# Softmax attention's end and the mixture's start: gate work in later slots, first expert products beside the last output's turnings

## The edit

First gate batch (group 0): its logits move from slot 61 (n = 7, p = 5) to slot 65 (n = 8, p = 1) on PE, with the DVE stages 5 and 6 on them going to n = 8, p = 1, ACT's exponential to n = 8, p = 2, and DVE's stages 7 to 15 to n = 8, p = 3. The turning of the resulting gates goes from slot 67 to the mixture of group 0, with ACT's copy of it. The turning of the gate input of group 2 goes from slot 69 to slot 72, with ACT's copy. After the slots, the products of group 0 for DVE with k = 0 stand between the last group's turning by token and its turning back, those with k = 1 behind the turning back, and the last output's projection behind the hidden layer of the second batch; on ACT the copy of the turned output comes before the gelu. The waits follow the moved operations.

```diff
@@ -507,7 +507,7 @@
                     normalised_t(n + 1, n + 2)
-                if p == 0 and n in (GROUPS - 1, GROUPS):
+                if p == 0 and n in (GROUPS - 1, GROUPS, GROUPS + 1):
                     gate_input(n - (GROUPS - 1))
@@ -525,7 +525,7 @@
                     ln_norm((n + 2) % GROUPS, n + 2, "xnT_ps" if n < GROUPS - 1 else "t2_ps", min(n + 2, GROUPS) if n < GROUPS - 1 else 1)
-                if p == 6 and n == GROUPS - 1:
+                if p == 2 and n == GROUPS:
                     gate_exp(0)
@@ -536,10 +536,7 @@
                 if n == GROUPS and p == 4:
-                    gates_by_expert(0)
                     ln_norm(2, LN2 + 2, "t2_ps", 2)
-                if n == GROUPS and p == 5:
-                    gate_input(2)
             raw_out(GROUPS - 1, 1)
@@ -567,6 +564,8 @@
                 scaled_products(g, 0)
+                if g == 0:
+                    gates_by_expert(0)
                 if g + 1 < GROUPS:
@@ -588,8 +587,8 @@
+            normalised_out(GROUPS - 1)
             gate_gelu(1)
-            normalised_out(GROUPS - 1)
             for g in range(GROUPS):
@@ -1098,10 +1097,11 @@
                     step(v.tensor_scalar_mul(tg[:, 2:3], tg[:, 2:3], 1 / (SCALE1 * SCALE1)))
+                if n == GROUPS and p == 1:
                     dve.wait_ge(S["moe_consts"], 1)
...
                         gate_stage(0, k)
-                if n == GROUPS and p == 1:
+                if n == GROUPS and p == 3:
                     for k in range(7, 16):
@@ -1352,7 +1352,7 @@
                 elif known(n, 3):
-                    pe.wait_ge(S["gt_ready"], 1)
+                    pe.wait_ge(S["o_tok"], GROUPS - 1)
                 else:
@@ -1375,7 +1375,7 @@
                     pe.wait_ge(S["moe_consts"], 1)
-                    pe.wait_ge(S["v_ready"], GROUPS)
+                    pe.wait_ge(S["x1_ready"], GROUPS - 2)
                 elif known(m, 2):
@@ -1390,7 +1390,7 @@
                 if known(m, 1):
-                    pe.wait_ge(S["m_T"], GROUPS)
+                    pe.wait_ge(S["hid_ready"], 2)
                 for j, n in enumerate(BATCHES[m]):
@@ -1520,10 +1520,11 @@
                     pe.wait_ge(S["hid_ready"], 1)
+                if n == GROUPS - 2:
                     pe.wait_ge(S["lmax"], 1)
-                if n == GROUPS - 2:
+                    pe.wait_ge(S["m_T"], GROUPS)
+                if n == GROUPS - 1:
                     pe.wait_ge(S["t2_ready"], 3)
-                if n == GROUPS - 1:
                     pe.wait_ge(S["o_tok"], n)
@@ -1572,14 +1573,8 @@
                     gate_hidden(0)
-                if p == 3 and n == GROUPS:
-                    transpose_gates(0)
-                if p == 5 and n == GROUPS:
-                    gate_transposes(2)
                 if p == 4 and n < GROUPS:
                     values(n)
-                if p == 5 and n == GROUPS - 1:
-                    gate_logits(0)
                 if p == 6 and 2 <= n:
@@ -1589,6 +1584,8 @@
                     project_out(n - 3)
+                if p == 1 and n == GROUPS:
+                    gate_logits(0)
                 if 9 + LEAD <= s:
@@ -1623,15 +1620,15 @@
             def mix_group(g):
-                pe.wait_ge(S["x_high"], g + 1)
-                pe.wait_ge(S["x_low"], g + 1)
-                for_vector(g, 0)
-                if g == 0:
-                    project_out(GROUPS - 1)
+                if g > 0:
+                    pe.wait_ge(S["x_high"], g + 1)
+                    pe.wait_ge(S["x_low"], g + 1)
+                    for_vector(g, 0)
                 for_scalar(g, 0)
-                if g % 2 == 1:
+                if g == 0 or g % 2 == 1:
                     transpose_gates(batch_of(g))
-                for_vector(g, 1)
+                if g > 0:
+                    for_vector(g, 1)
                 if g % 2 == 0:
@@ -1653,8 +1650,14 @@
             pe.wait_ge(S["pa_free"], GROUPS * 16)
+            pe.wait_ge(S["x_high"], 1)
+            pe.wait_ge(S["x_low"], 1)
+            for_vector(0, 0)
             out_by_feature(GROUPS - 1)
+            pe.wait_ge(S["e_exp"], GROUPS * 16)
+            for_vector(0, 1)
             gate_hidden(1)
+            project_out(GROUPS - 1)
             for g in range(GROUPS):
```

## The program it belongs to

```python
x = x + tanh(g_xattn[0]) * softmax_attention(layernorm(x), ctx)      # 16 heads of 8, causal
xf = layernorm(x)                                                    # mixture of experts, E = 20, K = 2
h = gelu(xf @ wg1 + bg1, approximate=False)
probs = softmax((h @ wg2 + bg2)[:, :E])
top_vals, top_idx = top_k(probs, K)
gates = zeros.at[token, top_idx].set(top_vals)
for We_e, be_e, g_e in experts:
    y = y + g_e[:, None] * (xf @ We_e + be_e)
x = x + tanh(g_ffn[0]) * y
x = x + tanh(g_xattn[1]) * linear_attention(layernorm(x), ctx)
x = x + tanh(g_ffn[1]) * binary_mlp(layernorm(x))
```

## The kernel as it stood

| | value |
|---|---|
| time, median of 3 runs | 611.06 us (609.25 to 613.27) |
| time of the profiled execution | 610.1 us |
| its span | 608.2 us |
| PE busy | 502.3 us, 83% |
| DVE busy | 471.0 us, 77% |
| ACT busy | 398.5 us, 66% |
| POOL busy | 350.0 us, 58% |
| mean granted PE clock | 0.923 |

### Profiler output for the unedited kernel

How to read it: one execution, slowest core, us unless ns; L and a number is a source line. 1 busy time by engine, 2 the same in 40 slices (tenths; PEclk the granted TensorE clock), 3 DMA queues, 4 the chain that set the end, 5 groups by cost and what they waited for, 6 DMA issues and landing times. The chain is left out here.

```text
span 608.2 us, 16527 instructions
## 1 busy us (share of the span) xinstructions
PE 502.3 (83%) x5874; PEld 288.7 (47%) x5874; DVE 471.0 (77%) x1283; ACT 398.5 (66%) x949; POOL 350.0 (58%) x508
## 2 busy tenths in 40 slices
PE   3778888888785888998989885877788767999996
PEld 1445555555562543443434333555555544555553
DVE  4577878888656739889797975899999988677663
ACT  3335787787858547897978775767666753565551
POOL 6754656666545718788887893677776763100100
PEclk9965999999966779999999986999999977999999
DMA  7365322333001000000000003333333200000001
GB/s 207 82 141 161 80 51 57 89 91 75 5 1 39 1 1 1 1 2 1 2 0 2 0 2 86 88 89 88 86 78 72 68 25 2 18 17 26 26 17 36
DMA packets 30301, 29.07 MB, mean 48 GB/s; under 512 B 4312, under 2 KB 26768, under 8 KB 30240
## 3 DMA queue, kind: packets, MB, share of 16 engines
q1 hardware_dynamic: 28272, 25.84, 16.9%
q0 software_dynamic: 1104, 2.23, 1.6%
q10 hardware_dynamic: 864, 0.20, 0.2%
HBM read 9.11 MB, written 2.10 MB: 18 GB/s over the span
## 5 line engine op out<-in xcount | busy, mean ns | idle before, releaser
L798 POOL TENSOR_SCALAR_AFFINE_SELECT Eq<-Eq 128x512 f32<-128x512 f32 x128 | 81.5, 660 | 69.9 <-ACT Eq L490 69.7
L490 ACT ACTIVATE Eq<-PB 128x512 f32<-128x512 f32 x128 | 69.6, 600 | 31.8 <-PE PB L1430 31.7
L723 POOL TENSOR_TENSOR rstd<-veps,halfneg 128x4 f32<-128x4 f32 x33 | 34.0, 1029 | 78.2 <-DVE veps L897 76.1
L984 DVE TENSOR_REDUCE rowmax<-PA 128x4 f32<-128x512 f32 x86 | 57.1, 685 | 24.7 <-PE PA L1421 14.6
L562 ACT ACTIVATE Eq<-PO,G 128x128 f32<-128x128 f32 x256 | 69.3, 394 | 8.2 <-PE PO L1601 8.2
L829 POOL TENSOR_TENSOR Eq<-Eq 128x512 f32<-128x512 f32 x48 | 59.9, 1272 | 7.0 <-ACT Eq L562 6.6
L369 ACT ACTIVATE xn<-X,shift,rstd 128x128 f32<-128x128 f32 (+1 forms) x132 | 54.3, 487 | 10.9 <-POOL shift L725 10.6
L1463 PE MATMUL PO<-Eq,Vpad 128*32 128x128 f32 x1024 | 48.4, 305 | 10.3 <-ACT Oraw L475 8.7
L1133 DVE SCALAR_TENSOR_TENSOR X<-PA,G,X 128x128 f32<-128x128 f32 x160 | 43.2, 341 | 10.1 <-PE PA L1601 9.9
L1133 DVE SCALAR_TENSOR_TENSOR X<-PB,G,X 128x128 f32<-128x128 f32 x160 | 43.0, 339 | 0.9 <-PE PB L1601 0.4
L984 DVE TENSOR_REDUCE rowmax<-PO 128x4 f32<-128x512 f32 x42 | 28.8, 685 | 10.7 <-PE PA L1421 10.6
(11 more groups left out here) (325 smaller groups left out, 1511.2 us busy)
## 6 DMA issues: line engine op xcount, KB each, us to landing
Kst<-KS SPq DMA_DIRECT2D x64, 128.0 KB, 2.7
Qst<-QS SPq DMA_DIRECT2D x64, 128.0 KB, 2.7
ctxg<-in_ctxT SPq DMA_DIRECT2D x17, 256.0 KB, 2.9
out_x<-X SPq DMA_DIRECT2D x8, 256.0 KB, 2.3
We<-in_We POOLq DMA_DIRECT2D x1, 1280.0 KB, 10.1
X<-in_x SPq DMA_DIRECT2D x2, 256.0 KB, 4.3
Qst<-mT SPq DMA_DIRECT2D x32, 8.0 KB
k<-in_k POOLq DMA_DIRECT2D x1, 256.0 KB, 4.5
```

Of the source, the lines that this page charges most:

```text
L490: nc.scalar.activation(Eq[c % NE][:, :, :].rearrange("s q t -> s (q t)"), PB[c % 2][:, :], ACT.Exp)\
L723: g_.tensor_tensor(rstd[:, :], veps[:, :], halfneg[:, :], ALU.pow).then_inc(S["ln_pow"], 1)
L798: g_.affine_select(out=Eq[c % NE][:, :, :], in_=Eq[c % NE][:, :, :], compare_op=ALU.is_ge, fill=0.0, base=0, pattern=[[0, QUADS], [1, T]], ...
L984: v.reduce_max(rowmax[:, b, i, :], PA[c % 3][:, :].rearrange("t (q s) -> t q s", q=QUADS), AX.X)\
```

## On the chip

Change in run time: -1.6%.

| | before | after |
|---|---|---|
| time, median | 610.15 us (4 runs, 608.18 to 613.27) | 601.14 us (4 runs, 599.37 to 601.54) |
| span of the profiled execution | 608.2 us | 597.6 us |
| PE busy | 502.3 us, 83% | 494.3 us, 83% |
| mean granted PE clock there | 0.923 | 0.956 |

The ratio is 0.9841, with a 95% interval of 0.9809 to 0.9874: 9.0 us less. The profiled execution after is the fastest of its four; the other three had a mean clock of 0.933 to 0.937 and took 600.76 to 601.54 us. One execution of all that follow, 615.81 us with the gates' turning alone moved, counts as slow.

A forecast was written before the change was run, and what follows sets the result against it. No engine was full; PE's queue, held by waits on gate work, delayed a chain to the mixture's end. 4.3 + 6.3 - 3.0 + 1.7 = 9.3 us, less 1.3 us, gave 8 us: 603.0 us, range 599.5 to 608.5 us.

The forecast's parts named there:

- Taking the logits and the wait behind them out of slots 61 and 62 gives 4.3 us.: Early slots on PE: removing waits of 1.21 and 1.18 us and the logits' 1.86 us gains 4.3 us.
- Taking the turning (transposing) of the gates and of the third gate input out of the late slots gives 6.3 us.: Late slots on PE: removing waits of 2.00 and 2.72 us and work of 0.47 and 1.12 us gains 6.3 us.
- What is put back costs up to 3.0 us.: Slots 65 and 72 on PE: logits of 1.86 us and input's turning of 1.12 us cost 3.0 us at most.
- The start of the mixture gives 1.7 us.: After the slots: products fill PE's 1.74 us idle before the last turning back; 1.7 us counted and no more.
- 1.3 us off for DVE's longer queue and for ACT as the limit of some slots.: Deduction of 1.3 us: gate's chain precedes weight parts and division on DVE; ACT, 4.81 us busy in 190 to 195 us, limits.
- The slower end, 613 us: DVE's longer queue holds division and last weight part, moved products run at half clock: 613 us; slower by over 1% 0.04.

## Review

### Why the prediction was right

603.0 us was forecast (range 599.5 to 608.5 us) and 601.14 us measured; 8 us of gain were forecast from the durations before and 9.0 us came. The main cause is the one named: gate work of the mixture stood in PE's in-order queue among the last slots of the attention (a slot is one pair's turn) and held it while it waited for ACT and DVE. The kernel with only the start of the mixture reordered took 608.67 us and the whole change 601.14 us, so moving that gate work to later slots is worth 7.5 us of the 9.0 us. The clock is not the main cause: the slowest of the four executions of the changed kernel, 601.54 us at a mean clock of 0.936, is 6.6 us below the fastest of 26 of the kernel before, 608.14 us at 0.932, and 6.9 us below the one of those with the highest mean clock, 608.48 us at 0.951. The sum came out near partly by luck, by terms that erred both ways.

- *Taking the logits and the wait behind them out of slots 61 and 62 gives 4.3 us.* The place was right, the size depends on the clock. The first wait was for ACT's copy of the values and the second for DVE's first operation on the logits. At a like clock (a mean of 0.66 of full in 165 to 180 us in both), slots 60 to 64 took 14.46 us before and 12.12 us with the logits moved, 2.3 us less; where the clock stayed up they took 9.30 us. By time, putting only the logits back cost 3.1 us (604.23 for 601.14 us), and 3 to 4 us between executions of like mean clock.
- *Taking the turning (transposing) of the gates and of the third gate input out of the late slots gives 6.3 us.* Too much: it gives 4.0 us in slots 64 to 71 (22.12 to 18.13 us), and 4.4 us by time (608.67 us with only the start changed, 604.23 us with these two moves as well). The step that was mis-sized is the adding up of waits. When PE no longer waits 2.72 us for the normalised input it waits 2.48 us for the raw output, which ACT copies right behind the same normalising; ACT is busy for 10.00 us of 10.00 us there. Moved alone, the third input shortened these slots by 2.32 us: what goes is its own 1.12 us and the 1.21 us in which PE then waited for ACT's copy of it. The gates' turning moved alone shortened them by 1.66 us, not by the 2.47 us that it held.
- *What is put back costs up to 3.0 us.* In the changed kernel it cost nothing that the traces show. Slots 64 to 66 took 4.65 us with the logits in them and 4.66 us in the kernel with only the logits put back early; slot 71 to the last turning took 11.79 us with the third input's turning in slot 72, and 11.79 us in the kernel with only that turning put back early, at a lower clock there (0.76 for 1.00 in 198 to 203 us); before it took 11.58 us. POOL was busy for 4.98 us of those 5.00 us in the changed kernel, so the turning seems to fill time in which PE waits for others; no run shows this by itself. At half the clock the turning was not free: with the third input's turning alone moved the same stretch took 13.41 us, and with the gates' turning alone moved, which puts nothing there, 12.36 us.
- *The start of the mixture gives 1.7 us.* It gave 1.5 us in the first pair of traces (17.04 to 15.57 us), 1.4 and 2.5 us in the two pairs that differ in the start alone, and 1.0 to 1.5 us by time (602.16 us with the old order in the changed kernel; 608.67 us for 610.15 us with the new order alone). That DVE's first mixing comes 12 us sooner was rightly not counted: ACT's first product came 9.0 us sooner, the bias 9.7 us.
- *1.3 us off for DVE's longer queue and for ACT as the limit of some slots.* The first half was not needed: DVE waited 2.60 us for the last-but-one output's turning in the kernel after, so its queue did not hold that output. The second half came true and was too small: ACT as the limit is what made 4.0 us of the 6.3 us above. The slower end, 613 us, needed a held DVE queue and a half clock at the start. The latter came (0.54 from 207 to 211 us), but the kernel before had it there as well (0.50 from 212 to 221 us), and the start still took 1.5 us less.

The stretches as measured (with 0.2 us lost between slot 71 and the last turning) give 2.3 + 4.0 - 0.2 + 1.5 = 7.6 us, and 2.8 us more where the clock stays up in slots 60 to 64. The measured 9.0 us lies between. That the clock stays up more often after the change was not shown: one of four executions of it has a mean of 0.956, and the other three have 0.933 to 0.937, where 26 executions of the kernel before range from 0.921 to 0.951. Single terms of 1 to 3 us are near the width of the intervals (about 2 to 3 us each side), so by time alone the split among them is rough; it rests on one trace of each kernel, and the 7.5 us for all slots is well clear.

### What to carry to other kernels

Work of a later phase that is slipped into an in-order queue can cost its wait more than its work (here 2.00 and 2.72 us of waiting for 0.47 and 1.12 us of work); put it behind the slot whose data it needs, where that engine waits for another anyway. When two waits stand in a row, look at what the releasing engine does next before adding them: here the second was for the instruction that the same engine ran next, and a wait of 2.72 us became one of 2.48 us. And where a kernel's engines leave TensorE idle in part, compare two traces by stretches with the granted clock beside each, since a difference of 2.8 us in four slots was the clock's here and no work of the change.

### What the runs showed of the hardware

The same instructions at the same place got different clocks. In the kernel after and in the one that differs from it only behind the slots, PE was granted 1.00 and 0.50 in 168 to 176 us, after like work (9.17 and 8.89 us busy in 155 to 166 us, both at 1.00) and the same wait of 1.47 us for ACT; in the second the clock fell between 166 and 167 us (0.88 there, 0.50 behind). The stretch of slots 60 to 64 took 9.30 and 12.12 us. At the half clock, 1.2 GHz, a turning of two banks took 1.94 to 1.97 us in place of 1.09 us. The Trainium skill, in "TensorE: Matmul & The Clock Gate", section "What's actually happening", says that the activity is judged in windows that run free of the kernel, so that the moment of a change depends on where in one the work lands; the two traces agree with that and do not prove it.

ACT's change of function table for the gelu took 1.28 us of its queue, and so did the change back for the exponentials (163.00 us in the kernel before); PE waited 1.47 us for ACT right behind it. The Trainium skill gives about 1283 ns for the table load itself in "ScalarE: Activation LUTs", section "What ACT_TABLE_LOAD costs", and the trace agrees.
